# Softmax weights written from PSUM by ScalarE and VectorE, with identity and mean as TensorE products

**Trace summary.** One profiled execution on the slowest core, in us unless ns is written; L12 is line 12 of the kernel. 1 busy time (PEld: TensorE's weight loads), 2 busy tenths in 40 slices (PEclk: granted clock), 3 DMA queues, 4 the chain that ended last, 5 costly groups with the idle time before them and its releaser, 6 DMA issues. The chain is left out here.

```text
span 2416.0 us, 45454 instructions
## 1 busy us (share of the span) xinstructions
PE 2044.3 (85%) x12746; PEld 1184.2 (49%) x12746; DVE 2067.1 (86%) x3833; ACT 1697.1 (70%) x4251; POOL 1078.2 (45%) x1111
## 2 busy tenths in 40 slices
PE   2577988988898888898889889889888988988876
PEld 1244555545555554554545555455554545555543
DVE  6567899889888888999989999898999989998865
ACT  3457777777777686787767778777876877787651
POOL 3134444544444353544444454444544544454431
PEclk6889999999999998999999999999999999999987
DMA  1233544454444455454445544444443444445432
GB/s 54 49 61 70 97 96 91 100 93 93 92 99 90 86 95 96 85 100 95 94 81 108 95 86 99 92 97 95 94 99 85 97 95 90 94 97 100 84 70 61
DMA packets 741632, 214.83 MB, mean 89 GB/s; under 512 B 706464, under 2 KB 741152, under 8 KB 741408
## 3 DMA queue, kind: packets, MB, share of 16 engines
q1 hardware_dynamic: 741408, 212.54, 44.2%
HBM read 19.53 MB, written 16.78 MB: 15 GB/s over the span
## 5 line engine op out<-in xcount | busy, mean ns | idle before, releaser
L1188 PE MATMUL gu_ps<-wgu_hi,xT 128*128 128x512 f16 (+1 forms) x3072 | 933.6, 368 | 64.9 <-DMA xT<-f_dq 44.5
L573 POOL TENSOR_TENSOR tile_area<-tile_area,h_rs 128x704 f32<-128x704 f32 x256 | 379.7, 1483 | 675.3 <-DVE h_rs L1009 675.3
L1188 PE MATMUL gu_ps<-wgu_lo,xT 128*128 128x512 f16 (+1 forms) x1536 | 564.9, 368 | 0.0
L1252 PE MATMUL out_ps<-wd_hi,hT 128*128 128x256 f16 x1536 | 382.6, 289 | 178.9 <-DMA hT<-h_dq 178.7
L1188 PEld LDWEIGHTS gu_ps<-wgu_hi,xT 128*128 128x128 f16 x3072 | 305.4, 99 | 398.8 <-issue 56.2
L1252 PE MATMUL out_ps<-wd_lo,hT 128*128 128x256 f16 (+1 forms) x1536 | 396.1, 290 | 0.0
L1051 DVE SCALAR_TENSOR_TENSOR tile_area<-gu_ps,gu_unit,tile_area 128x704 f32<-128x704 f32 x256 | 236.3, 923 | 85.6 <-ACT tile_area L890 44.7
L890 ACT ACTIVATE tile_area<-gu_ps,gu_unit 128x704 f32<-128x704 f32 x256 | 215.6, 842 | 129.6 <-PE gu_ps L1188 128.9
L1252 PEld LDWEIGHTS out_ps<-wd_hi,hT 128*128 128x128 f16 x1536 | 157.7, 103 | 248.6 <-issue 169.1
L720 ACT ACTIVATE h_y<-tile_area 128x704 bf16<-128x704 f32 x256 | 200.6, 784 | 84.1 <-POOL tile_area L573 82.4
L1188 PE MATMUL out_ps<-xs_hi,pT 128*128 128x256 f16 x1024 | 190.4, 274 | 63.2 <-DMA pT<-p 60.4
(11 more groups left out here) (168 smaller groups left out, 4247.4 us busy)
## 6 DMA issues: line engine op xcount, KB each, us to landing
x<-in_L_attn_x SPq DMA_DIRECT2D x32, 512.0 KB, 3.9
out<-x_later SPq DMA_DIRECT2D x32, 512.0 KB, 3.3
hT<-h_dq SPq DMA_TRANSPOSE x256, 3.6
pT<-p SPq DMA_TRANSPOSE x128, 2.8
xT<-f_dq SPq DMA_TRANSPOSE x64, 4.3
w_raw<-in_L_ffn_w_down SPq DMA_DIRECT2D x1, 704.0 KB, 6.8
w_raw<-in_L_ffn_w_gate SPq DMA_DIRECT2D x1, 640.0 KB, 4.4
w_raw<-in_L_ffn_w_up SPq DMA_DIRECT2D x1, 640.0 KB, 5.2
```

The costliest lines, as they stand in the source:

```text
L573: g.tensor_tensor(blocks(h_xq[:, n % 2, :], FB), blocks(hid[:, n % 2, :], FB), per_block(h_rs[:, n % 2, 0:FB], FB), ALU.mult).then_inc(xq_ ...
L1188: ins = t_.matmul(dst, x, y, start=(i == 0), stop=(i == len(todo) - 1))
L1252: ins = t_.matmul(out_bank(turn_down[n]), h, w, start=(i == 0), stop=(i == len(terms) - 1))
```

**Old kernel.**

| what | value |
|---|---|
| three runs, median (lowest to highest) | 2418.92 us (2418.31 to 2423.77) |
| the profiled execution, its own time | 2417.81 us |
| its span, first to last instruction | 2416.0 us |
| mean granted TensorE clock, of full speed | 0.949 |

**Reference program.**

```python
x = x + 0.5 * ffn(layernorm(x))
x = x + attn(layernorm(x))
x = x + 0.5 * ffn(layernorm(x))

def attn(x):                      # 512 x 256 per sequence
    q, k = x @ Wq.T + bq, x @ Wk.T + bk
    attn = softmax(q @ k.T / sqrt(256))
    attn = eye(512) + attn
    attn = attn - mean(attn, axis=-1, keepdims=True)
    return attn @ x

def ffn(x):                       # hidden width 704; fp4_linear rounds x and w to FP4 in blocks of 16
    return fp4_linear(silu(fp4_linear(x, w_gate)) * fp4_linear(x, w_up), w_down)
```

**Modification.** In attention, the exponentials are written back over the scores in `sc_ps`, and stay there. ACT makes `s_scale` from `s_rsum` and reads `sc_ps` to write the first half of the weights; DVE reads `sc_ps` and the first half to write the second half. POOL does nothing for the softmax any more: `s_one`, `s_nmean`, `prob` and `expo` are gone. The mean is no longer subtracted from the weights: `attend` multiplies every token tile by a constant matrix, `own_sp` (scaled identity less 2/512) for the query's own tile and `other_sp` (minus 2/512) for the three others, in both halves of the tokens. That makes 20 matmuls in place of 14. The next scores, and the small product `rho` that uses the same bank, wait for the second halves.

The order in `emit` is new on all engines, and so are some ages:

- PE: before, q0 (4), att0 (5), rho (4), q1 (4), down (4), gate_up 0 and 1 (0), scores (2), gate_up 2 (0), att1 (5), with ages in brackets. After, gate_up 0 (0), rho (4), att0 (5), gate_up 1 (0), q0 (3), att1 (5), scores (2), gate_up 2 (0), q1 (3), down (3).
- DVE: a slot now begins, behind the front's maxima, the sums' inverse, the score maxima and the addition of att1, with `hid`. Then follow `h_am`, `h_dq` low half of the tile two slots back, the residual addition, the first weight half-remainder, the row maximum, `h_sl`, `h_t`, `h_s`, the second remainder, `h_q`, `h_rs` and the other half of `h_dq`. The front's two rounding steps move from age 2 to age 1, its last product from age 3 to age 2.
- ACT: the two pairs of squares of an afront stand ahead of Silu in the slot (the second pair stood behind it); the first weight halves stand behind `h_y`.
- SP: the order is xT, aT high half, pT 0, load of x, pT 1, aT low half, hT, store. Each DMA still waits for the same writers.
- POOL: `h_xq` at age 2 of its list (before: 3), the afront's `a_ve` and `a_rstd` at age 2.

```diff
-A_TURNS = (("q0", "afront", 4), ("q1", "afront", 4))
+A_TURNS = (("q0", "afront", 3), ("q1", "afront", 3))
-OUT_TURNS = (("att0", "query", 5), ("down", "tile", 4), ("att1", "query", 5))
+OUT_TURNS = (("att0", "query", 5), ("att1", "query", 5), ("down", "tile", 3))
...
-            g.tensor_scalar(eye_sp[:, :], ident[:, :], SP, 0.0, ALU.mult, ALU.add).then_inc(ident_done.sem, 1)
+            g.tensor_scalar(own_sp[:, :], ident[:, :], SP, -2.0 * SP / TOKENS, ALU.mult, ALU.add).then_inc(ident_done.sem, 1)
+            g.memset(other_sp[:, :], -2.0 * SP / TOKENS).then_inc(ident_done.sem, 1)
...
# POOL, taken out
-                    g.tensor_tensor(p16[:, 0, 1, :], prob[:, 0, :], p16[:, 0, 0, :], ALU.subtract).then_inc(p_lo_done.sem, 1)
-                    g.tensor_tensor(p16[:, 1, 1, :], prob[:, 1, :], p16[:, 1, 0, :], ALU.subtract).then_inc(p_lo_done.sem, 1)
-                    g.tensor_scalar(prob[:, 0, :], expo[:, 0, :], s_scale[:, 0:1], s_nmean[:, 0:1],
-                    g.tensor_scalar(prob[:, 1, :], expo[:, 1, :], s_scale[:, 1:2], s_nmean[:, 1:2],
-                    g.tensor_tensor(s_one[:, :], s_sum[:, :], s_rsum[:, :], ALU.mult).then_inc(one_done.sem, 1)
-                    g.tensor_scalar(s_scale[:, :], s_rsum[:, :], SP, 0.0, ALU.mult, ALU.add).then_inc(scale_done.sem, 1)
-                    g.tensor_scalar(s_nmean[:, :], s_one[:, :], 1.0, -SP / TOKENS, ALU.add, ALU.mult).then_inc(nmean_done.sem, 1)
...
# ACT
+                    a_.activation(s_scale[:, :], s_rsum[:, :], ACT.Copy, scale=SP).then_inc(scale_done.sem, 1)
-                    a_.activation(expo[:, 0, :], sc_ps[:, 0, :], ACT.Exp, scale=score_unit[:, :], bias=s_bias[:, 0:1],
+                    a_.activation(sc_ps[:, 0, :], sc_ps[:, 0, :], ACT.Exp, scale=score_unit[:, :], bias=s_bias[:, 0:1],
-                    a_.activation(p16[:, 0, 0, :], expo[:, 0, :], ACT.Identity, scale=s_scale[:, 0:1],
+                    a_.activation(p16[:, 0, 0, :], sc_ps[:, 0, :], ACT.Copy, scale=s_scale[:, 0:1]).then_inc(p_hi_done.sem, 1)
...
# DVE, twice per query (i = 0, 1)
+                    dve.wait_ge(scale_done.sem, scale_done.at(a + 1, pair))
+                    dve.wait_ge(p_hi_done.sem, p_hi_done.at(2 * a + 1, pair))
+                    if pair is not None or a >= 1:
+                        dve.wait_ge(pT_in[0].sem, pT_in[0].at(16 * a, pair))
+                    v.scalar_tensor_tensor(out=p16[:, 0, 1, :], in0=sc_ps[:, 0, :], scalar=s_scale[:, 0:1],
+                                           in1=p16[:, 0, 0, :], op0=ALU.mult, op1=ALU.subtract).then_inc(p_lo_done.sem, 1)
...
# PE
-                                [(eye_sp[:, :], xs_hi[:, t, :]), (eye_sp[:, :], xs_lo[:, t, :])])
+                                [((own_sp if k == t else other_sp)[:, :], xs[:, k, :])
+                                 for k in range(TILES) for xs in (xs_hi, xs_lo)])
...
-                        pe.wait_ge(exp_done.sem, exp_done.at(2 * a - 1, pair))
+                        pe.wait_ge(p_lo_done.sem, p_lo_done.at(2 * a - 1, pair))
                     scores(half, 0).then_inc(score_full.sem, 1)
```

More of the change, by code:

```diff
@@ L508, in emit @@
             def emit(s, pair):
[L509 to L530, removed]
                 if s.front[1] is not None:
@@ L570, in emit @@
+                if s.tile[2] is not None:
+                    n = s.tile[2]
                     pool.wait_ge(rs_done.sem, rs_done.at(n + 1, pair))
@@ new lines, in emit @@
+                if s.tile[1] is not None:
+                    n = s.tile[1]
+                    dve.wait_ge(lifted.sem, lifted.at(n + 1, pair))
+                    v.scalar_tensor_tensor(out=h_t[:, n % 2, :], in0=h_y[:, n % 2, :], scalar=ROUND_MIN,
+                                           in1=h_xq[:, n % 2, :], op0=ALU.max, op1=ALU.add).then_inc(t_done.sem, 1)
+                if s.front[1] is not None:
+                    f = s.front[1]
+                    dve.wait_ge(f_lifted.sem, f_lifted.at(f + 1, pair))
+                    v.scalar_tensor_tensor(out=f_t[:, :], in0=f_y[:, :], scalar=ROUND_MIN, in1=f_xq[:, :],
+                                           op0=ALU.max, op1=ALU.add).then_inc(f_t_done.sem, 1)
@@ new lines, in emit @@
+                if s.query[3] is not None:
+                    a = s.query[3]
+                    dve.wait_ge(scale_done.sem, scale_done.at(a + 1, pair))
+                    dve.wait_ge(p_hi_done.sem, p_hi_done.at(2 * a + 2, pair))
+                    if pair is not None or a >= 1:
+                        dve.wait_ge(pT_in[1].sem, pT_in[1].at(16 * a, pair))
+                    v.scalar_tensor_tensor(out=p16[:, 1, 1, :], in0=sc_ps[:, 1, :], scalar=s_scale[:, 1:2],
+                                           in1=p16[:, 1, 0, :], op0=ALU.mult, op1=ALU.subtract).then_inc(p_lo_done.sem, 1)
@@ new lines, in emit @@
+                if s.tile[1] is not None:
+                    n = s.tile[1]
+                    dve.wait_ge(t_done.sem, t_done.at(n + 1, pair))
+                    v.scalar_tensor_tensor(out=h_q[:, n % 2, :], in0=h_y[:, n % 2, :], scalar=ROUND_MIN,
+                                           in1=h_t[:, n % 2, :], op0=ALU.max, op1=ALU.subtract).then_inc(q_done.sem, 1)
+                if s.query[4] is not None:
+                    a = s.query[4]
+                    seq, t = a // QPS, 2 * (a % QPS) + 0
+                    dve.wait_ge(out_full.sem, out_full.at(turn_att0[a] + 1, pair))
+                    v.scalar_tensor_tensor(out=x2[:, seq % 2, t, :], in0=out_bank(turn_att0[a]), scalar=1.0 / (SP * SX),
+                                           in1=x1[:, seq % 2, t, :], op0=ALU.mult, op1=ALU.add).then_inc(out_added.sem, 1)
@@ L1240, in emit @@
+                if s.tile[0] is not None:
+                    n = s.tile[0]
+                    gate_up(n, 2).then_inc(gu_full.sem, 1)
+                if s.afront[3] is not None:
+                    b = s.afront[3]
                     if pair is not None or turn_q1[b] >= 1:
```

672 lines of the change are left out of this document (321 added, 351 removed).

**Outcome.** New time over old: 0.9908, so faster.

The changed kernel takes 2393.6 us (median of 4 runs, 2389.2 to 2397.4), against 2418.6 for the kernel before on the same chip. The ratio is 0.9908, with a 95% interval of 0.9879 to 0.9936: 0.9% faster. The prediction said 2393. The number is right; several of the terms that add up to it are not, as will be seen.

What follows compares the result with a forecast made beforehand. Neither VectorE (86% busy) nor TensorE (85%) was taken as the bound alone; each waits for the other at certain slots. 2417.8 + 86 - 54 - 57 = 2393 us, 1.0% faster; range 2340 to 2480.

Steps and rivals of the forecast that it cites:

- Remainders, +86 us: VectorE's queue: two remainders per query added, 128 in all at 0.67 us each, 86 us more; lower bound 0.
- Relief, -54 us: VectorE no longer held by GpSimd, from mean less median of `h_s` and `h_dq`'s low half: 54 us less, bounds 0 and 183.
- Waits, -57 us: Waits in slots 0, 4 and 5 together: -1.8 us per iteration, -57 us in 32.
- (a): Slot 0: both pairs of squares stand ahead of Silu of slot 7, so the 2.19 us wait becomes 1.2.
- (b): Slot 4: TensorE idles 1.5 us, not 3.06, its clock doesn't fall, and VectorE's wait of 1.87 us goes.
- Step (c): Slot 5: attend has 20 matmuls, not 14, and att1 stands ahead of `gate_up` 2: a new wait of some 1.1 us.
- At nothing: ScalarE's PSUM reads and added `s_scale`, SyncE's transposes, longer tenure of `sc_ps`, constants made once: counted as costing nothing.
- the first: VectorE's queue: the first remainder waits for ScalarE's first half; slower, 2457 us at 1 us of lateness; chance 0.18.
- the second: TensorE takes the bound: clock falls in slot 4, or scores wait for the remainders; slower, 2453 us; chance 0.15.
- Rival 3: Gains and costs cancel: half the waits of (a) and (b) stay; 2416 us, no change; chance 0.12.

Runs made afterwards that it cites:

- the tiny operations: The changed kernel with seven dead GpSimd instructions per query, as many as before, but only 4 columns wide: 2401.8 us, ratio 0.9953 to the kernel before.
- att1_late: The changed kernel with TensorE doing att1 behind `gate_up` 2 and VectorE adding its result behind `h_am`: 2377.0 us, ratio 0.9851 to the kernel before.
- attend_narrow: The changed kernel with attend's six `other_sp` products cut from 256 to 16 columns, TensorE's list as long: 2359.6 us, ratio 0.9781 to the kernel before.
- before_long_list: The kernel before with six 16-column products with a matrix of zeros added to every attend: 2400.8 us, ratio 0.9952 to the kernel before.
- the dead subtractions: The changed kernel with two 128x512 subtractions per query put back on GpSimd, on scratch nobody reads: 2417.5 us, ratio 1.0022 to the kernel before.

**Why the prediction was right in sum and wrong in its terms.**

**Remainders, +86 us.** The row was right (0.75 us), its price was not: cutting two thirds of it gave 8 us, with an interval that reaches below zero. The step that failed is "Nothing hides this where VectorE is the last ... I take 86". VectorE is the last only until `gate_up` 2 or the scores are late, and in slots 4 and 7 they nearly are. With a third of the remainders' time the same iteration takes as long, and TensorE ends it. The prediction named that cover for slot 7 ("without that cover another 1.1"; 0.86 was measured) but counted the cover at nothing and what covers it at full price. The lower end, 0, was nearer.

**Relief, -54 us.** That GpSimd's subtractions hold VectorE was right, and the size roughly: 38 us in the kernel before, 17 to 28 when the subtractions are put back in the changed one (against the tiny operations, and against the kernel itself; 28 is the nearer, since the tiny operations' loss in slot 4 is not in the kernel with the subtractions). But of the two lines that make up the 54 only `h_s` was held by them; the 24 us of `h_dq`'s low half were not (610 ns with narrow remainders too), and `h_sl` was held in its place. In all the rows lost 71 us in four lines. And VectorE's time is worth less than one for one, as with the remainders.

**Waits, -57 us.** In an iteration without a return they fell by 1.17 us, for 1.8 predicted. Slot 0 came out as said (1.03 for 1.2), for another reason than (a): the squares give 0.26 us there and nothing in time. The rest goes with ScalarE's wait for the residual addition, 1.94 us before and 0.57 after; this is read from the rows, no run changed it alone. In (b) TensorE idles 1.83 us, for 1.5 predicted, and its clock stays up, as said; 0.7 of the 1.87 us remain. That the clock is what counts there, and not the idle time as such, the kernel before shows by itself: in 6 of its 28 iterations the clock stayed at 1.00 behind an idle stretch as long as in the others, and the maxima waited 0.65 to 0.72 us. One of them, TensorE, the stretch behind as a window (the granted clock is the third number from its end), and VectorE:

```profile
1203.56 0.28 PE L1252 MATMUL out_ps<-wd_hi,hT 128*128 128x256 f16 x1 [3.07 <-DMA hT<-h_dq]
```

```profile
1203.56:1207.20 3.64, 3.52 (x23) 2.09 (x24) 3.57 (x9) 3.20 (x11) 3.64 (x5) 1.00 0.53 99
```

```profile
1211.30 1.23 DVE L1025 TENSOR_REDUCE s_nmax<-sc_ps 128x2 f32<-128x1024 f32 x1 [0.65 <-PE sc_ps L1188]
```

Step (c) was right: 1.37 us for 1.1, and att1_late (0.26) and attend_narrow (0.59) take most of it away.

**At nothing.** ScalarE was right. Left out altogether were the loop returns and the end. TensorE's longer list stopped the fetch that lengthened some returns. That is worth 12 us by before_long_list, or half of the measured gain. By the profiled executions it is 4 x 4.7 = 19 us, from the four long returns (75.7 us in the mean) and the others (71.0). The end lost 14 us, of which 7.6 are att1's place ahead of `gate_up` 2 (204.7 against 197.1).

So the sum 86 - 54 - 57 = -25 met a measured -25 by accident: a cost that was several times too high, gains that were too high, and two terms of opposite sign that were not there at all. Compared with a kernel before whose list is as long, the change is worth 0.9908 / 0.9952, 0.4%, with 0.3% to either side. Of the rivals, the first never showed, and the second only as the price of the six products, 31 us, inside a gain. Rival 3 has a slip in its sum: the waits of (a) and (b) are 91 us in 32 iterations, half of them 46, and it took half of that once more; by its own words it stands at 2439, slower, and not at 2416. The forecast does not rest on it.

The interval of a difference between two ratios reaches 7 to 11 us to either side. So the 8 us of the remainders cannot be told from nothing, and the 11 and 14 us only just can; 17, 28, 31 and 33 us are clear of it. The 12 us of before_long_list are a ratio of their own, with 5 us to either side.

**What to carry to other kernels.**

Where two engines take turns as the last, an added or removed microsecond is priced by shortening that work alone and looking where the wait comes back; a sum of busy time and waits counts the same slack twice. Work that nobody waits for still costs if it holds another engine's instructions: compare means with medians on all lines of the neighbour, and look beside each long row for the work that held it. Look at loop returns, fill and drain in rows of their own, and give a kernel compared with another a list of the same length.

**What the runs showed of the hardware that was not expected.**

**Instruction fetch.** A loop of about 140 us fetched instructions by DMA on every pass or on some passes (packets of 16 KB on q8, 0.34 MB in 21) in the three kernels with 12746 matrix products, and on none but the first in the eleven with 13514, whatever GpSimd's list held. Where it began at a loop return, the iteration was 4.7 us longer in the kernel before. Whose list it is, and why the longer one is spared, the trace does not say.

**TensorE's clock.** It stayed at 1.00 after an idle stretch of 1.83 us and fell to 0.54 after one of 2.04 us, with the same products ahead; but with the dead subtractions it stayed up after 2.05 us, and in six iterations of the kernel before after 3.0 to 3.2 us. The idle time alone does not decide it.

**GpSimd.** A 128x512 subtraction costs VectorE 0.34 us in the mean (43 us in 128) though its own row is 1.2 to 1.3 us long; a 128x512 scaling of one operand costs it at most 0.1 us (13 us in 128, the tiny operations among them).
